# One indirect gather in 44 replaced by row-by-row DMAs from SyncE and ScalarE, in the last graph layer's later hops

### Which function is being tuned?

```python
    a = tag / ssum[dst]
    feat0 = fe
    f = feat0
    for _ in range(HOPS):                     # HOPS = 5
        msg = f[src] * a[..., None]
        agg = jax.ops.segment_sum(msg, dst, num_segments=n)
        f = (1.0 - ALPHA) * agg + ALPHA * feat0
    rst = (f + feat.reshape(n, H, D)).reshape(n, -1)
```

### What was edited?

The four later hops run in a function of their own, `hop_phase`. The turns are taken in laps of eight, six laps and a tail of four turns, and the loop body is written out for eight turns. The last tile of the last group of turns 5, 6 and 7 of a lap, and of the last turn of the tail, is no longer gathered by GpSimd: 6 x 3 + 1 = 19 tiles of 832 in a hop. Their rows go to one of three buffers `lone`, each row by a DMA of its own whose address is a register that was loaded from `lines`, a copy of those tiles' source numbers in SBUF. Buffer 0 is filled by SyncE, buffer 1 by ScalarE, buffer 2 by half and half. SyncE issues up to 7 rows behind each group's index load, each batch of 7 behind one load of registers; ScalarE issues 32 rows in each of the turns 0 to 5, in batches of 16. VectorE scales a lone tile with an instruction of its own, and TensorE reads it from `lone`. At the start of each hop SyncE issues four small loads into `lines`. The host hands over the source numbers a second time as `src_lines`.

```diff
--- before.py
+++ after.py
@@ -413,6 +413,211 @@
                 dve.wait_ge(added, NT + BANKS * GT)
                 a = env.acc[0:M, 0:NWIN]
                 nc.vector.tensor_tensor(a, a, env.den[0:M, 0:NWIN], ALU.add)
+
+LAP = 8
+FULL_LAPS = TURNS // LAP
+TAIL = TURNS - FULL_LAPS * LAP
+ROW_PACE = 7
+SHARED_LINE = FULL_LAPS
+
+def lap_turns(engine, body):
+
+    with engine.Fori(0, FULL_LAPS) as lap:
+        for n in range(LAP):
+            body(lap, n, False)
+    for n in range(TAIL):
+        body(FULL_LAPS, n, True)
+
+def lone_tile(n, tail):
+
+    if tail:
+        return 2 if n == TAIL - 1 else None
+    return {5: 0, 6: 1, 7: 2}.get(n)
+
+def hop_phase(nc, env, table):
+
+    with ExitStack() as ctx:
+        tag = env.tag(ctx)
+
+        def sb(name, shape, dt=F32):
+            return ctx.enter_context(nc.sbuf_tensor(name + tag, shape, dt))
+
+        def sem(name):
+            return env.semaphore(name + tag)
+
+        rows = sb("rows", [P, RING, GT, F])
+        lone = sb("lone", [P, 3, F])
+        lines = sb("lines", [1, 3, FULL_LAPS + 1, P], I32)
+        idx = sb("idx", [P, RING, GT], I32)
+        onehot = sb("onehot", [P, RING, GT, P])
+        ready_mark = sb("ready_mark", [P, 1])
+        sums = ctx.enter_context(nc.psum_tensor("sums" + tag, [P, BANKS, GT, P], F32))
+        iota_near = ctx.enter_context(nc.psum_tensor("iota_near" + tag, [P, P], F32))
+        iota_copied, lines_loaded = sem("iota_copied"), sem("lines_loaded")
+        idx_loaded = [sem(f"idx_loaded{k}") for k in range(RING)]
+        fetched = [sem(f"fetched{k}") for k in range(RING)]
+        lone_fetched = [sem(f"lone_fetched{x}") for x in range(3)]
+        built = [sem(f"built{k}") for k in range(RING)]
+        scaled, summed, added = (sem(n) for n in ("scaled", "summed", "added"))
+
+        full, whole = 16 * GT, 16 * P
+        per_lap = sum(full - 16 if lone_tile(n, False) is not None else full for n in range(LAP))
+
+        def fetched_by(lap, n, k, tail):
+            if k < RING - 1:
+                return (lap * LAP + n) * full + full
+            return lap * per_lap + sum(full - 16 if lone_tile(m, tail) is not None else full for m in range(n + 1))
+
+        def pick(engine, kind, x, lap, first, count):
+            _, nodes = nc.values_load_multi_w_load_instructions(
+                lines[0:1, x, bass.ds(lap, 1), first:first + count].rearrange("o l p -> o (l p)"), engines=(kind,),
+                min_val=0, max_val=N_NODES - 1,
+                skip_runtime_bounds_check_because="a source is a node's number, and the padding is 0")
+            for i, node in enumerate(nodes):
+                engine.dma_start(lone[first + i:first + i + 1, x, :], table[bass.ds(node, 1), :]
+                                 ).then_inc(lone_fetched[x], 16)
+
+        block = ctx.enter_context(nc.Block())
+
+        @block.sync
+        def _(sp):
+            for x in range(3):
+                n = LAP - 3 + x
+                t = (n * RING + RING - 1) * GT + GT - 1
+                sp.dma_start(lines[0:1, x, 0:FULL_LAPS, :],
+                             env.ins["src_lines"][:, t:t + (FULL_LAPS - 1) * LAP * TURN + 1:LAP * TURN, :]
+                             ).then_inc(lines_loaded, 16)
+            sp.dma_start(lines[0:1, 2, SHARED_LINE, :], env.ins["src_lines"][:, NT - 1, :]).then_inc(lines_loaded, 16)
+
+            def body(lap, n, tail):
+                for k in range(RING):
+                    g = (lap * LAP + n) * RING + k
+                    j = n * RING + k
+                    sp.wait_ge(summed, g + 1)
+                    sp.dma_start(idx[:, k, :], env.src_groups[bass.ds(g, 1), :, :].rearrange("a p u -> (a p) u")
+                                 ).then_inc(idx_loaded[k], 16)
+                    if tail:
+                        spans = [(2, (j - RING) * ROW_PACE, min(P // 2, (j - RING + 1) * ROW_PACE))]
+                    else:
+                        a, b = j * ROW_PACE, min(P + P // 2, (j + 1) * ROW_PACE)
+                        spans = [(0, a, min(b, P)), (2, max(a, P) - P, b - P)]
+                    for x, first, end in spans:
+                        if 0 <= first < end:
+                            if j == 0 and not tail:
+                                sp.wait_ge(lines_loaded, 64)
+                            pick(sp, mybir.EngineType.SP, x, lap, first, end - first)
+            lap_turns(sp, body)
+
+        @block.scalar
+        def _(act):
+            act.wait_ge(lines_loaded, 64)
+
+            def body(lap, n, tail):
+                j = (lap * LAP + n) * RING
+                if n in ((1, 2) if tail else range(LAP - 2)):
+                    x = 2 if tail or n >= LAP - 4 else 1
+                    piece = P // 4
+                    first = P // 2 + (n - 1 if tail else n - LAP + 4) * piece if x == 2 else n * piece
+                    act.wait_ge(summed, j + 1)
+                    for begin in range(first, first + piece, 16):
+                        pick(act, mybir.EngineType.Activation, x, lap, begin, 16)
+            lap_turns(act, body)
+
+        @block.gpsimd
+        def _(pool):
+            def body(lap, n, tail):
+                turn = lap * LAP + n
+                for k in range(RING):
+                    pool.wait_ge(summed, turn * RING + k + 1)
+                    hold(pool, env, idx_loaded[k], turn * 16 + 16)
+                    for u in range(GT):
+                        if (k, u) == (RING - 1, GT - 1) and lone_tile(n, tail) is not None:
+                            continue
+                        nc.gpsimd.indirect_dma_start(
+                            rows[:, k, u, :], None, table,
+                            bass.IndirectOffsetOnAxis(ap=idx[:, k, u:u + 1], axis=0)).then_inc(fetched[k], 16)
+            lap_turns(pool, body)
+
+        @block.tensor
+        def _(pe):
+            pe.sem_inc(summed, RING)
+
+            def body(lap, n, tail):
+                turn = lap * LAP + n
+                for k in range(RING):
+                    g = turn * RING + k
+                    pe.wait_ge(built[k], turn + 1)
+                    pe.wait_ge(added, g * GT + GT)
+                    pe.wait_ge(scaled, g + 1)
+                    for u in range(GT):
+                        x = lone_tile(n, tail) if (k, u) == (RING - 1, GT - 1) else None
+                        ins = nc.tensor.matmul(sums[:, k % BANKS, u, :],
+                                               lhsT=rows[:, k, u, :] if x is None else lone[:, x, :],
+                                               rhs=onehot[:, k, u, :], start=True, stop=True)
+                    ins.then_inc(summed, 1)
+            lap_turns(pe, body)
+
+        @block.vector
+        def _(dve):
+            def build(g, k):
+                onehot_group(nc, env, onehot[:, k, :, :], g * GT, iota_near[:, :]).then_inc(built[k], 1)
+
+            def scale_rows(lap, n, k, tail):
+                g = (lap * LAP + n) * RING + k
+                x = lone_tile(n, tail) if k == RING - 1 else None
+                count = GT if x is None else GT - 1
+                dve.wait_ge(fetched[k], fetched_by(lap, n, k, tail))
+                v = rows[:, k, 0:count, :].rearrange("p u (h d) -> p (u h) d", d=DH)
+                w = env.W[:, bass.ds(g * GT * HEADS, count * HEADS)].unsqueeze(2).to_broadcast([P, count * HEADS, DH])
+                ins = nc.vector.tensor_tensor(v, v, w, ALU.mult)
+                if x is not None:
+                    dve.wait_ge(lone_fetched[x], lap * whole + whole)
+                    v = lone[:, x, :].rearrange("p (h d) -> p h d", d=DH)
+                    w = env.W[:, bass.ds((g * GT + count) * HEADS, HEADS)].unsqueeze(2).to_broadcast([P, HEADS, DH])
+                    ins = nc.vector.tensor_tensor(v, v, w, ALU.mult)
+                ins.then_inc(scaled, 1)
+
+            nc.vector.tensor_copy(iota_near[:, :], env.iota[:, :]).then_inc(iota_copied, 1)
+            dve.wait_ge(iota_copied, 1)
+            for g in range(AHEAD):
+                build(g, g)
+            nc.vector.memset(env.acc[:, 0:NWIN], 0.0)
+            nc.vector.memset(ready_mark[:, :], 0.0).then_inc(added, BANKS * GT)
+            scale_rows(0, 0, 0, False)
+
+            def body(lap, n, tail):
+                turn = lap * LAP + n
+                starts = window_starts(nc, mybir.EngineType.DVE, env, turn)
+                for k in range(RING):
+                    g = turn * RING + k
+                    if k < RING - 1:
+                        scale_rows(lap, n, k + 1, tail)
+                    elif not tail:
+                        if n < LAP - 1:
+                            scale_rows(lap, n + 1, 0, False)
+                        else:
+                            scale_rows(lap + 1, 0, 0, False)
+                    elif n < TAIL - 1:
+                        scale_rows(lap, n + 1, 0, True)
+                    dve.wait_ge(summed, g + RING + 1)
+                    for u in range(GT):
+
```

(9 more changed lines are left out.)

### What did one profiled run look like?

The page is one execution under the profiler, slowest core; times in us unless marked ns, Lnnn a source line. Parts: engine busy times, 40 slices in busy tenths (PEclk is TensorE's granted clock), DMA queues, the critical chain, the costliest instruction groups (busy, mean ns, idle before and its releaser), DMA issues. The chain is left out here.

```text
span 11132.7 us, 148365 instructions
## 1 busy us (share of the span) xinstructions
PE 5337.8 (48%) x24419; PEld 4454.2 (40%) x24419; DVE 5590.9 (50%) x17054; ACT 2448.2 (22%) x6677; POOL 7412.1 (67%) x8009
## 2 busy tenths in 40 slices
PE   3344444445777743443577754443444344444444
PEld 1233333333566643332466643333333333333333
DVE  7533333334477753334588864444444444444444
ACT  2322222223577740001465630000000000000002
POOL 6577767771377747774377747776777677767772
PEclk9999975556877765555677765555555555555556
DMA  1122222222555553221466642222222222222221
GB/s 28 35 53 53 53 55 53 53 53 97 200 159 158 158 117 83 53 53 40 135 172 169 170 120 53 53 53 57 53 53 53 57 53 53 53 57 53 53 53 38
DMA packets 944105, 880.00 MB, mean 79 GB/s; under 512 B 445670, under 2 KB 788304, under 8 KB 937458
## 3 DMA queue, kind: packets, MB, share of 16 engines
q0 software_dynamic: 266240, 603.67, 20.5%
q1 hardware_dynamic: 664148, 252.56, 8.9%
q10 hardware_dynamic: 13344, 20.50, 0.9%
HBM read 778.91 MB, written 117.36 MB: 81 GB/s over the span
## 5 line engine op out<-in xcount | busy, mean ns | idle before, releaser
L355 PE MATMUL sums<-onehot,rows 128*128 128x128 f32 x11648 | 3016.7, 441 | 4379.7 <-DVE rows L370 2488.4
L355 PEld LDWEIGHTS sums<-onehot,rows 128*128 128x128 f32 x11648 | 2593.0, 328 | 4804.1 <-DVE rows L370 2676.9
L289 POOL DMA_INDIRECT rows<-Ftab,idx x3328 | 3144.6, 945 | 1057.9 <-issue 1003.5
L398 DVE TENSOR_TENSOR acc<-acc,sums 128x128 f32 (+1 forms) x6240 | 1787.4, 286 | 2485.1 <-PE sums L355 1837.4
L289 POOL DMA_INDIRECT rows<-Htab,idx x2496 | 2358.4, 945 | 908.8 <-issue 617.1
L370 DVE TENSOR_TENSOR rows<-rows,W 128x512 f32<-128x512 f32 x832 | 575.9, 692 | 1869.0 <-DMA rows<-Ftab,idx 1869.0
L552 POOL DMA_INDIRECT big<-Ktab,idx x832 | 791.6, 951 | 574.5 <-DMA idx<-kidx_groups 324.4
L552 POOL DMA_INDIRECT big<-FTtab,idx x832 | 814.2, 979 | 463.6 <-issue 398.6
L84 DVE TENSOR_TENSOR onehot<-iota_near,dloc 128x512 f32<-128x512 f32 x1560 | 1064.1, 683 | 0.5 <-issue 0.2
L316 ACT ACTIVATE rows<-rows,eweight 128x128 f32<-128x128 f32 x1664 | 531.2, 390 | 1565.5 <-DMA rows<-Htab,idx 1565.5
L1209 ACT COPY staged<-acc 128x512 f32 (+1 forms) x28 | 17.3, 617 | 3280.8 <-PEq L1247 3222.1
(11 more groups left out here) (241 smaller groups left out, 4990.7 us busy)
## 6 DMA issues: line engine op xcount, KB each, us to landing
win<-Dtab SPq DMA_DIRECT2D x832, 68.0 KB
win<-Qtab SPq DMA_DIRECT2D x832, 64.0 KB
rows<-Ftab,idx POOLq DMA_INDIRECT x3328
Ktab<-kv SPq DMA_DIRECT2D x49, 1024.0 KB
rows<-Htab,idx POOLq DMA_INDIRECT x2496
idx<-in_src_groups SPq DMA_DIRECT2D x1664, 2.0 KB
headflags<-rowflags ACTq DMA_DIRECT2D x2, 10010.0 KB, 93.3
big<-Ktab,idx POOLq DMA_INDIRECT x832
```

What stands on the lines that cost most here:

```text
L289: nc.gpsimd.indirect_dma_start(rows[:, k, u, :], None, table, bass.IndirectOffsetOnAxis(ap=idx[:, k, u:u + 1], axis=0)).then_inc(fetched[k ...
L355: ins = nc.tensor.matmul(sums[:, k % BANKS, u, :], lhsT=rows[:, k, u, :], rhs=onehot[:, k, u, :], start=True, stop=True)
L398: nc.vector.tensor_tensor(a, a, sums[0:M, k % BANKS, u, :], ALU.add).then_inc(added, 1)
```

### What were the times without the change?

| | |
|---|---|
| time, median of 3 runs | 11146.47 us (11145.87 to 11148.07) |
| the profiled execution | 11134.53 us, its span 11132.7 us |
| mean granted TensorE clock | 0.633 |
| busy share of the span: PE, PEld, DVE, ACT, POOL | 48%, 40%, 50%, 22%, 67% |

### Faster or slower?

Run time stayed within half a per cent, down by 0.31%.

| | before | after |
|---|---|---|
| time, median of 9 runs | 11147.47 us (11144.31 to 11152.38) | 11113.53 us (11107.22 to 11120.92) |
| ratio | | 0.9969, 95% interval 0.9959 to 0.9980 |
| span of the profiled execution | 11132.7 us | 11114.9 us |

A forecast was written before the change was run, and what follows sets the result against it. GpSimd's gathers were taken to bound the four later hops; 23.8 us saved less 1.5 for line loads and 6.5 in the first lap gives 15.8 us a hop, 63 us in four, so 11083 us, range 11052 to 11150 us.

The forecast's parts named there:

- GpSimd sets the pace at 1.25 us a gather: Four later hops: each gather holds GpSimd 945 ns plus 0.30 us; 19 fewer save 23.8 us a hop, 95 us in four.
- The price lies on SyncE: Later hops: SyncE must still deliver each group's indices every 5 us besides the row DMAs; VectorE's scaling lies off the path.
- A group costs SyncE about 5.1 us: SyncE in the hops: 0.52 + 0.07 + 0.85 + 7 x 0.52 us a group, slightly more than the 5.0 us available.
- First lap of a hop, with no lead yet: First lap: SyncE waits for the lines to land, GpSimd runs at SyncE's pace, about 6.5 us lost by group 27.
- Later laps lose nothing: Running hop: index loads issued 11.7 us ahead, some 9.7 us after landing, cover SyncE's falling back; almost five free groups recover it.
- the forecast 5.25 us: SyncE's falling back in a running hop: about 3 us over 27 groups, a register load (1 us), a skipped gather (1.25 us).
- The line loads cost 1.5 us a hop: Start of each hop: four loads of lines delay the first index load by about 1.5 us.
- 15.8 us saved a hop: Each later hop: 23.8 - 1.5 - 6.5 = 15.8 us saved, 63 us in four hops.
- The way to the other side that was named: SyncE at 5.5 us a group falls back about 15 us a lap, stalling GpSimd every lap: about 11190 us; slower 0.15.
- The rival that single-row DMAs or longer code slow GpSimd's gathers: Hops, rival in the follow-up runs: without SyncE's single rows, half the loss or more stays, 11090 us or above; no chance given.

### Why was the prediction right in its mechanism, and too high in its gain?

The main cause: in the changed kernel GpSimd waits for SyncE. SyncE must load each group's indices and, in 27 of 32 groups, a batch of 7 row addresses and 7 row DMAs. That costs 5.27 us in most groups and 5.23 us in the mean, against the 5.00 us in which GpSimd gathers four tiles. Over half of the 95 us that the 76 skipped gathers are worth is lost to it and to the four line loads ahead of each hop; 34 us remain (11147.5 to 11113.5 us). With SyncE's rows replaced by whole DMAs of the table's first rows the same kernel was 76 us faster than before, and with the address batches merely moved to multiples of 32 bytes, so that loads of 7 registers take 1.10 instead of 1.63 us, it was 76 us faster too.

Point by point:

- **GpSimd sets the pace at 1.25 us a gather, so 19 skipped gathers are worth 23.8 us a hop.** Right. Where SyncE didn't hold them up, 813 gathers took 1014 us from first to last instead of 1038, 24 us less.
- **The price lies on SyncE, and VectorE's extra scaling is off the path.** Right. With the scaling and all row DMAs kept and only SyncE's register loads shortened, a hop's gathers took 1015 to 1016 us. ScalarE's half of the row DMAs replaced by whole ones left the kernel at 24 us faster than before, no better than the change as it is.
- **A group costs SyncE about 5.1 us.** A little low, for two misses that partly cancel. The row DMA was priced at 0.52 us, from DMAs of whole windows; it came every 0.41 us. The load of 7 registers was estimated at 0.85 us, below the 1.16 us of the one row there was for a load; it took 1.63 us in three groups of four. Only by luck did the two add up to nearly the measured 5.27 us.
- **First lap of a hop, with no lead yet: 6.5 us lost.** Right in kind, 7.4 to 8.0 us measured: index loads left only 2.4 to 3.4 us ahead of their gathers in the first 27 groups, against 10.5 us before the change. The near figure is in part luck. At 5.1 us a group, 27 groups and one skipped gather give 27 x 0.1 + 1.25 = 4.0 us, so the rest must have been for SyncE waiting until the lines have landed; it waited less than 0.2 us for them, and the pace of 5.23 us alone gives 27 x 0.23 + 1.25 = 7.5 us.
- **Later laps lose nothing, since a lead of 9.7 us is enough.** This step missed, on both sides. The lead was read too long: counted by fours from the first gather of the hop, the index load at 8723.32 us in the trace of before belongs to the gather at 8733.77 us and not to the one at 8735.02 us, so it left 10.5 us ahead and not 11.7. At the start of a later lap of the changed kernel it was 9.2 us, and less the load's own 2.4 us that is 6.8 us to spare. And SyncE fell back further than the forecast 5.25 us: 27 groups at 5.23 us and GpSimd 1.25 us earlier after a skip make about 7.5 us. So the lead falls to 2.4 to 2.6 us by groups 24 to 27 of each lap, and each of five laps loses about 0.9 us, 4.5 us a hop. With all tiles gathered the lead fell only to 3.3 us, and these laps lost almost nothing.
- **The line loads cost 1.5 us a hop.** Low: 2.8 us. Three of the four took 0.66 to 0.83 us each on SyncE's queue, not the 0.33 us of an index load.

Forecast were 15.8 us saved a hop. Measured it is 23.8 - 2.8 for the line loads - 7.7 in the first lap - 4.8 in the rest of the hop = 8.5 us, 34 us in four hops. The range, 11052 to 11150 us, held the time because its upper part left room for a SyncE slower than estimated. The way to the other side that was named, SyncE at 5.5 us a group, was near: at 5.23 us, a third of the way from 5.1 to 5.5, nearly half of the forecast gain was gone.

The rival that single-row DMAs or longer code slow GpSimd's gathers has fallen for this kernel: with 9728 row DMAs and the same 7.00 MB of code fetched, but shorter register loads, the gathers took 945 ns each as before. Longer code may still have a part in SyncE's own pace: of its 5.23 us a group, about 0.07 us are the pauses that come every 128 instructions.

Left open: the phases ahead of the hops, which the change doesn't touch, ended 2 to 16 us later in the five profiled executions of changed kernels than in the one of before. One execution of before is too little to tell a shift from spread. From the end of those phases to the last gather of the fourth hop, the kernel with the change saved 34 us, with SyncE's rows in whole-tile DMAs 87, with ScalarE's 28, with the batches moved 82, and with all tiles gathered it lost 40. The times say 34, 76, 24, 76 and a loss of 45, so up to 11 us between the hops and the times are not explained.

### What carries over to other kernels?

Work that moves from a bound engine to an idle queue is free only while that queue keeps up with the bound engine in every stretch that its lead doesn't cover, and not in the mean: here a lap cost SyncE less time than GpSimd, and 60 us of 95 were lost all the same, because the queue that brought the rows also fed the bound engine its indices. Add up what a queue does in one period, put it beside the period, and look at the start of each phase, where a ring's lead doesn't exist yet. When a queue turns out to be late by a few per cent, a cheaper form of one of its instructions may be enough: with another layout of 7 integers the gain was 76 us instead of 34.

### What did the runs show of the hardware?

- A load of 7 consecutive 4-byte values from SBUF into SyncE's registers took 1.10 us where they began at a multiple of 16 bytes and 1.63 us where they didn't, in every lap; a load of 16 took 1.16 us in the attention phases of the kernel before. The shortest loads of all, of one value, took 0.47 us; the Trainium skill, "DMA: Bandwidth & Descriptors", Latency and other measured facts, names about 600 ns as the floor of such a load, and here the measurement decides. Why the beginning matters isn't shown.
- A DMA of one 512-byte row with its address in a register left SyncE every 0.41 us and ScalarE every 0.37 us, while DMAs of whole windows left SyncE every 0.52 us in the attention phases of the kernel before; the instruction itself lasted 0.23 against 0.33 us.
- When GpSimd's indices came late, part of the delay was recorded as a longer gather and not as a wait, as far as the rows tell: of 51 gathers of 0.98 to 1.47 us in the changed kernel (0.945 us otherwise), 37 were the second of a group whose index load had left less than 3.6 us ahead. Ten others stood in groups with ample lead, so a long gather alone doesn't prove a late load.
- While SyncE issued its row DMAs, it paused for 0.30 to 0.38 us about every 128 recorded instructions, in the changed kernel and in the one with the batches moved. What the pause is isn't shown.
